# The last sums of a mixture-of-experts layer spread over TensorE, VectorE and GpSimd

**Profiler page.** The page is one execution under the profiler, slowest core; times in us unless marked ns, Lnnn a source line. Parts: engine busy times, 40 slices in busy tenths (PEclk is TensorE's granted clock), DMA queues, the critical chain, the costliest instruction groups (busy, mean ns, idle before and its releaser), DMA issues.

```text
span 127.2 us, 2801 instructions
## 1 busy us (share of the span) xinstructions
PE 112.4 (88%) x851; PEld 87.0 (68%) x855; DVE 97.5 (77%) x476; ACT 61.7 (48%) x170; POOL 58.7 (46%) x82
## 2 busy tenths in 40 slices
PE   6988999999999998999899799999999699999300
PEld 2438885786887776787675557876876599999200
DVE  4797698896699999989899867779453399068982
ACT  2187368567269942335442524455444200681671
POOL 2283144665997410000000687787777882005670
PEclk9999999999999999999999999999999999999995
DMA  3991000000079380000000387455311100792036
GB/s 115 315 358 31 0 0 0 5 0 3 0 253 362 137 268 9 5 0 0 8 0 0 104 215 216 137 142 79 76 41 55 61 11 3 232 327 106 0 122 208
DMA packets 9894, 12.73 MB, mean 100 GB/s; under 512 B 1548, under 2 KB 7310, under 8 KB 9874
## 3 DMA queue, kind: packets, MB, share of 16 engines
q1 hardware_dynamic: 6962, 7.02, 17.4%
q0 software_dynamic: 1504, 3.71, 10.5%
q10 hardware_dynamic: 1408, 1.77, 3.9%
HBM read 7.60 MB, written 5.05 MB: 99 GB/s over the span
## 4 chain that ended last, share of the span: by engine, by line
PE 39%; DVE 22%; DMA 13%; issue 8%; ACT 7%; POOL 6%; ACTq 1%; DVEq 1%; POOLq 0%
DMA y<-ytab 6%; PE bank L1175 6%; DMA ytab<-ye,dst 5%; ACT xn L602 5%; PE bank L1248 5%; PE bank L1253 5%; POOL ytab L553 4%; PE bank L1198 3%; PE bank L1268 3%; PE bank L1207 3%; DMA x_in<-in_L_attn_x 2%; PE bank L1411 2%; PE bank L1222 2%; DVE reached L923 2%; DVE pick L884 2%
## 5 line engine op out<-in xcount | busy, mean ns | idle before, releaser
L474 POOL TENSOR_TENSOR rstd<-var,half 128x4 f32<-128x4 f32 x16 | 17.0, 1060 | 27.7 <-DVE var L757 19.0
L528 POOL DMA_INDIRECT xg<-htab,tok x13 | 13.5, 1036 | 29.0 <-DVE tok L1069 25.1
L658 ACT ACTIVATE gu<-bank 128x256 f32<-128x256 f32 x32 | 13.8, 442 | 18.7 <-PE bank L1253 18.7
L1248 PE MATMUL bank<-hT,w1s 128*128 128x256 f32 x64 | 20.2, 397 | 0.0
L1253 PE MATMUL bank<-hT,w3s 128*128 128x256 f32 x64 | 19.7, 390 | 0.0
L1175 PE MATMUL bank<-idle 128*128 128x512 bf16 x62 | 16.4, 405 | 1.4 <-DVE idle L763 1.3
L1289 PE MATMUL bank<-w2m,gu 128*128 128x128 f32 x128 | 15.1, 277 | 1.1 <-issue 1.1
L553 POOL DMA_INDIRECT ytab<-ye,dst x13 | 14.2, 1095 | 4.0 <-issue 3.0
L1289 PEld LDWEIGHTS bank<-w2m,gu 128*128 128x128 f32 x128 | 14.6, 192 | 1.5 <-issue 1.5
L659 ACT ACTIVATE upc<-bank 128x256 f32<-128x256 f32 x32 | 13.7, 444 | 0.0
L1253 PEld LDWEIGHTS bank<-hT,w3s 128*128 128x128 f32 x64 | 11.5, 190 | 1.3
(11 more groups left out here) (178 smaller groups left out, 216.8 us busy)
## 6 DMA issues: line engine op xcount, KB each, us to landing
ytab<-zeros POOLq DMA_DIRECT2D x8, 256.0 KB, 3.9
htab<-h SPq DMA_DIRECT2D x4, 264.0 KB, 2.8
y<-ytab SPq DMA_DIRECT2D x4, 256.0 KB, 5.2
y<-ytab ACTq DMA_DIRECT2D x4, 256.0 KB, 6.0
out<-x_in SPq DMA_DIRECT2D x3, 256.0 KB, 2.2
cst<-in_constants SPq DMA_DIRECT2D x1, 661.5 KB, 5.8
w1e<-in_L_ffn_ew SPq DMA_DIRECT2D x5, 128.0 KB, 2.8
w3e<-in_L_ffn_ew SPq DMA_DIRECT2D x5, 128.0 KB, 2.9
```

The lines of the kernel that those rows point to most:

```text
L474: g_.tensor_tensor(rstd[k][:, q], var[k][:, q], half[:], ALU.pow).then_inc(s_r[k], 1)
L528: g_.indirect_dma_start(out=xg[:, place, :], out_offset=None, in_=htab[:, :], in_offset=bass.IndirectOffsetOnAxis(ap=rows_at, axis=0), bou ...
L658: s_.activation(gu[:, at, half_], bank[UP_BANK[u]][:, 0:256], ACT.Silu)
L1248: t_.matmul(bank[UP_BANK[u]][:, 0:256], w1s[:, k // HB, 128 * (k % HB):128 * (k % HB) + 128], hT[:, at:at + 256], start=True, stop=True)
```

**Old kernel.**

| What | Value |
|---|---|
| Time, median of 3 runs (lowest to highest) | 130.19 us (129.76 to 130.26) |
| The profiled execution: its own time, its span | 129.08 us, 127.2 us |
| Busy in the span: PE, DVE, ACT, POOL | 88%, 77%, 48%, 46% |
| Last scatter issued; loads of `y` issued (trace) | from 104.30 us; from 107.45 us |
| Granted TensorE clock, mean of the span | 0.986 |
| Chain that ended last: PE, DVE, DMA, ACT, POOL | 39%, 22%, 13%, 7%, 6% |
| First three gathers start at (trace) | 70.16, 71.48, 73.06 us |
| Last operation of VectorE's token lists for the third gather ends (trace) | 72.80 us |

**Reference program.**

```python
def _L0_ffn_ref(x, gate_w, gate_b, ew1, ew3, ew2, sw1, sw3, sw2):
    ...
    idxs, ys = jax.vmap(per_expert)(jnp.arange(n_experts), ew1, ew3, ew2)
    out = jnp.zeros_like(flat).at[idxs.reshape(-1)].add(ys.reshape(-1, Dx))
    shared = jax.vmap(lambda w1, w3, w2: _swiglu(flat, w1, w3, w2))(sw1, sw3, sw2)
    out = out + shared.mean(0)
    return out.reshape(Bx, Tx, Dx)
x = L0_attn_x
x = x + _layernorm(_L0_attn_ref(_layernorm(x, axis=-1)), axis=-1)
x = x + _layernorm(_L0_ffn_ref(_layernorm(x, axis=-1), ...), axis=-1)
```

**Change tried.** VectorE now adds group 0's shared result (from PSUM) and its choices itself, into `y`; TensorE makes no identity matmuls for group 0. GpSimd adds the choices of group 2, ahead of its first `normalise` of this stage. VectorE adds the choices of group 3 behind the statistics of group 1. ScalarE reads group 0 from `y`. TensorE's `sums(1)` comes behind `down_part(3, 2)` as before, with no `sums(0)` ahead. On GpSimd the waits of the gathers on `s_gt` and `s_dst` are left out for the first AHEAD (4) experts, and the wait on `s_hw` is made once, ahead of all gathers.

```diff
+            pool.wait_ge(s_hw, 64)
             last_token, last_result = pool.to_reg(N), pool.to_reg(2 * N - 1)
...
             def gather(j, k):
-                pool.wait_ge(s_gt, j + 1 - AHEAD + START)
-                pool.wait_ge(s_dst, j + 1 - AHEAD + START)
-                pool.wait_ge(s_hw, 64)
+                if j >= AHEAD:
+                    pool.wait_ge(s_gt, j + 1 - AHEAD + START)
+                    pool.wait_ge(s_dst, j + 1 - AHEAD + START)
...
-                pool.wait_ge(s_gt, j + 2 - AHEAD + START)
-                pool.wait_ge(s_dst, j + 2 - AHEAD + START)
-                pool.wait_ge(s_hw, 64)
+                if j + 1 >= AHEAD:
+                    pool.wait_ge(s_gt, j + 2 - AHEAD + START)
+                    pool.wait_ge(s_dst, j + 2 - AHEAD + START)
                 gather_rows(tok[:, 3 * j + 2:3 * j + 3], 3 * k + 2, k)
...
             places(pool, n, scatter_and_gather)
+            q = group(2)
+            pool.wait_ge(s_yl[2], 32)
+            g_.tensor_tensor(y[:, q, :], y[:, q, :], y[:, NT + q.start:NT + q.stop, :], ALU.add).then_inc(s_choices[2], 1)
             for b in range(B):
                 normalise(3, b, True)
...
-                    last = norm(3, t, total[:, t, :], sum_of(t))
+                    last = norm(3, t, total[:, t, :], sum_of(t) if b else y[:, t, :])
...
             def end_stats(b):
-                dv.wait_ge(s_sum, b + 1)
-                stats(3, b, lambda i, t: sum_of(t))
+                dv.wait_ge(s_sum, b + 1) if b else dv.wait_ge(s_first_sum, 1)
+                stats(3, b, lambda i, t: sum_of(t) if b else y[:, t, :])
...
-            add_choices(0), add_choices(1), end_stats(0), add_choices(2), add_choices(3), end_stats(1)
+            def first_sum():
+                q = group(0)
+                dv.wait_ge(s_choices[0], 1)
+                dv.wait_ge(s_sum, 1)
+                v.tensor_tensor(y[:, q, :], bank[SUM_BANK[0]][:, :].rearrange("p (t d) -> p t d", t=4), y[:, q, :],
+                                ALU.add).then_inc(s_first_sum, 1)
+
+            add_choices(0), first_sum(), add_choices(1), end_stats(0), end_stats(1), add_choices(3)
             end_stats(2), end_stats(3), residual(0), residual(1), residual(2)
...
             def sums(g):
-                pe.wait_ge(s_y3, g + 1)
+                pe.wait_ge(s_choices[g], 1)
...
-            downs(0), downs(1), downs(2)
-            down_part(3, 0)
-            sums(0)
-            down_part(3, 1), down_part(3, 2)
+            downs(0).then_inc(s_sum, 1)
+            downs(1), downs(2)
+            down_part(3, 0), down_part(3, 1), down_part(3, 2)
             sums(1)
             down_part(3, 3)
             sums(2), sums(3)
```

More of the change, by code:

```diff
@@ L316, in build @@
         s_yl = [sem(f"y{g}_loaded") for g in range(B)]
-        s_y3 = sem("choices_added")
+        s_choices, s_first_sum = [sem(f"choices{g}_added") for g in range(B)], sem("first_group_summed")
         s_n = sem("number_of_experts_ready")
@@ L1148, in add_choices @@
                 dv.wait_ge(s_yl[b], 32)
-                v.tensor_tensor(y[:, q, :], y[:, q, :], y[:, NT + q.start:NT + q.stop, :], ALU.add).then_inc(s_y3, 1)
-            add_choices(0), add_choices(1), end_stats(0), add_choices(2), add_choices(3), end_stats(1)
+                v.tensor_tensor(y[:, q, :], y[:, q, :], y[:, NT + q.start:NT + q.stop, :],
+                                ALU.add).then_inc(s_choices[b], 1)
+            def first_sum():
[5 more added lines that the diff above has]
+            add_choices(0), first_sum(), add_choices(1), end_stats(0), end_stats(1), add_choices(3)
             end_stats(2), end_stats(3), residual(0), residual(1), residual(2)
@@ L1287, in down @@
             def down(t, k):
-                t_.matmul(sum_of(t),
+                return t_.matmul(sum_of(t),
                           gu[:, SU * (t // 4) + k, 128 * (t % 4):128 * (t % 4) + 128],
-                          w2m[:, k, :], start=t in (0, 4, 8, 12, 14) and k == 0, stop=False)
+                          w2m[:, k, :], start=t in (0, 4, 8, 12, 14) and k == 0, stop=t == 3 and k == SU - 1)
             transpose_h(0)
@@ L1433, in down_part @@
                 for t in range(4 * c, 4 * c + 4):
-                    down(t, k)
+                    last = down(t, k)
+                return last
             def downs(c):
                 for k in range(SU):
-                    down_part(c, k)
+                    last = down_part(c, k)
+                return last
             def sums(g):
-                pe.wait_ge(s_y3, g + 1)
+                pe.wait_ge(s_choices[g], 1)
                 for t in group_tiles(g):
```

**Forecast.** The prediction took VectorE to bound the last stage from 113.64 us on; 0.8 us there plus 0.1 us from gather waits turned 130.19 into 129.3 us, said as 129.4 us with handover losses, between 128.8 and 130.1.

**After the run.** The edit hardly moved the run time (-0.42%).

| Kernel | Median, us | Lowest to highest | Runs |
|---|---|---|---|
| before | 129.41 | 128.92 to 130.26 | 14 |
| after | 128.94 | 128.25 to 129.29 | 14 |

The ratio after to before is 0.9958, with a 95% interval of 0.9938 to 0.9978: the change takes off 0.42%, about 0.5 us. The kernel before has here a median of 129.41 us over 14 runs, which replaces the 130.19 us of its first three; the difference of 0.47 us is the one to explain.

What follows compares the result with a forecast made beforehand.

Steps and rivals of the forecast that it cites:

- VectorE's own sum of group 0 fits into its pause: Last stage: the sum takes 0.7 us within VectorE's 0.91 us wait for group 1's load; first statistics stay near 113.64 us.
- VectorE runs from there nearly without a pause: Last stage from 113.64 us: VectorE is the bound, drops 0.69 us work and 0.34 us waiting; last statistics end near 120.35.
- Second statistics hardly a pause behind the first: Last stage: without group 0's identity matmuls, group 1's end near 115.1 us; its statistics start at 115.2 instead of 116.80 us.
- The addition takes an estimated 1.5 us: GpSimd's addition for group 2: load lands near 114.6 us, addition ends near 116.1 us, in time for TensorE.
- GpSimd beside VectorE: If GpSimd's addition takes 2.5 us or more beside VectorE's traffic, the powers queue and time is 130.7 us; slower: chance 0.09.
- ScalarE makes up the delay of the first power: Last stage: GpSimd's addition delays only the first power, by some 0.8 us; ScalarE's 1.2 us idle ahead of group 1 absorbs it.
- 0.1 us from the gather waits: GpSimd's gathers: shorter waits matter only for the third, which starts 0.26 us behind its tokens; 0.1 us may reach the end.

**Why the prediction was right, and where it was off.**

The forecast was 0.8 us less, 129.4 us with a range of 128.8 to 130.1 us. The kernel took 128.94 us, inside the range. The gain was 0.47 us (ratio 0.9958, interval 0.9938 to 0.9978): the direction was right, the size about half. The best chance, 0.58, stood on faster by over 0.5%; the measured 0.42% falls to "within 0.5%", which had 0.33, though the interval reaches both. That the time fell inside the range is partly luck: the forecast started from 130.19 us, the median of three runs, and over 14 runs the kernel before is at 129.41 us. With the full 0.8 us taken off that, the time would have been 128.6 us, below the range.

**The main cause of the gain** is the new order of the last stage. On one chip, against 129.20 us for the kernel before, the whole change took 128.88 us, the new last stage with the old gather waits 128.86 us, and the shorter gather waits alone 129.13 us. In the kernel before, the statistics of group 1 stood behind two additions and a wait for group 3's load and began 3.16 us after those of group 0. In five profiled executions with the new order and GpSimd's addition (the whole change twice, once with the old gather waits, and twice with the addition held back until VectorE's variance of group 0 is done, one of these with less TensorE work) they began 1.46 to 2.55 us after them.

**The cause of the missing half** is that VectorE, the bound of the stage, does not run without a pause as the forecast had it. It lost 0.46 to 1.08 us in each of those five executions, in one of three places:

- Ahead of group 2's statistics, 0.46 to 0.56 us in three executions. GpSimd's addition of group 2's choices ended at 116.87 to 117.37 us, TensorE's identity matmuls follow it, and VectorE waits for them.
- Ahead of group 1's statistics, 0.88 us in one: TensorE's down projections weren't done.
- In the variance of group 0, an operation on 4 columns, 1.08 us in one: it took 1.24 instead of 0.16 us beside GpSimd's addition. TensorE ended group 1's matmuls only at 115.55 us, so at most some 0.5 us of this was VectorE's to lose.

The runs point to group 2's addition as the largest part. With group 2's choices left out, and so the wait for its load and the addition gone, the kernel took 128.39 us against 129.32 us: 0.93 us less, where the whole change gives 0.3 to 0.5 us. But the two intervals, 0.9898 to 0.9951 and 0.9938 to 0.9978, overlap a little, and the run takes away the wait and the hold-up together. Against the hold-up as the larger part speaks that with the addition held back until the variance is done the kernel was 0.30 us faster than before, like the whole change; its interval, 0.1 to 0.9 us, leaves room for some. And the two executions with the earliest loads (issued at 106.76 and 107.13 us), the second of them close to the median of its kernel (128.85 against 128.94 us), show no wait for group 2 at all. So what each of the three places takes from the median is not shown.

Point by point:

- VectorE's own sum of group 0 fits into its pause: right. The first statistics started 6.37 us behind the issue of the loads, 6.19 us before the change.
- VectorE runs from there nearly without a pause: this is the step that failed, in every one of the five executions, by the 0.46 to 1.08 us above.
- Second statistics hardly a pause behind the first, at 115.2 us: right where the loads come late beside TensorE's down projections (1.46 to 1.47 us from start to start in three executions), wrong where they don't. With loads issued at 106.76 us VectorE waited 0.88 us for TensorE, and with loads issued at 107.13 us it was held by GpSimd's addition. The prediction took one execution's loads as the time of all.
- The addition takes an estimated 1.5 us, ends near 116.1 us, "in time for TensorE": the price was near (1.26 to 1.29 us). The load was taken to land near 114.6 us, 7.15 us after its issue; where nothing else held the addition it began 7.69 to 7.87 us after. In the first profile of the kernel after it still ended at 116.11 us and in time, because the loads were issued 0.32 us sooner than in the kernel before: luck. In the second profile TensorE waited 0.75 us for it, and 0.78 us in the one with the addition held back.
- GpSimd beside VectorE: the prediction had its danger only as an addition of 2.5 us or more. The danger came the other way round, with VectorE as the one held.
- ScalarE makes up the delay of the first power: right. From the start of the last statistics to VectorE's last operation all nine traces take 4.46 to 4.58 us, and the residual of group 2 waits 0.33 to 0.45 us for ScalarE, as it did before (0.33 us).
- 0.1 us from the gather waits: not seen. With them alone the kernel was 0.07 us faster (ratio 0.9995, interval 0.9967 to 1.0023), too coarse for 0.1 us; but the trace shows no path for it. The first gather starts 0.55 us sooner behind its tokens, and the third starts where it did, because it waits for the tokens of the second expert.

What stays open: how often the loads come so early that TensorE or the hold-up costs VectorE time; and why a kernel with the addition held back and the last two parts of group 3's down projection (8 matmuls) left out had a median of 129.49 us, 0.45 us above the one with all its matmuls, although its trace shows the same last stage.

**What to carry to other kernels.**

When work is taken off the busiest engine, ask of each later group when its load lands and what stands between that and the engine, and take the landing from the trace (issue to the first reader that had to wait), not from the spacing of its neighbours. Here it made no measurable difference whether VectorE or GpSimd added group 2's choices (128.94 and 128.88 us): in the second profile of the kernel after, most of the time that VectorE saved came back as a wait of 0.46 us. One profile of each kernel can't judge a gain of half a microsecond when the last stage starts at a time that varies by 1.8 us: measure stretches from the event that varies, look at a second profile of the same kernel, and let medians decide.

**What the hardware showed that was not expected.**

- A VectorE operation on 4 columns took 1.24 us instead of 0.16 us beside an fp32 addition of two SBUF operands on GpSimd (1.29 us), and ended with it. The statistics of 128 columns, from PSUM, took their usual time beside such an addition (4 in 0.88 us, at 115.92 us against 116.11 to 117.37 us in a second profile), and so did the aggregation of them from SBUF (0.38 us). In the other direction GpSimd's power on 4 columns takes 1.00 to 1.06 us beside statistics, and 1.38 to 1.54 us beside a VectorE addition of two SBUF operands.
- ScalarE's four normalised tiles took 1.65 us with `y` in SBUF as source and 1.50 us from PSUM.
- The first 24 matmuls, which keep TensorE busy from 1.27 us on, took 6.69 us in the profile before and 8.02 us in the one after, where they made the first transposes late and moved the token lists by 0.53 us. The diff doesn't touch these matmuls, and over the nine traces of this case they took 6.69 to 8.20 us. It doesn't explain why the two spans are nearly equal: the loads of `y` were issued at 107.13 us in the kernel after, sooner than the 107.45 us before, and from there to VectorE's last operation it took 16.96 against 16.77 us. The stretches 4 to 6.5 us, before and then after (length, then busy us of PE, PEld, which is TensorE's weight load, DVE, ACT and POOL with their instructions, granted clock, DMA share, GB/s):

```profile
4.00:6.50 2.50, 2.50 (x13) 1.07 (x11) 2.40 (x18) 0.00 (x0) 0.97 (x1) 1.00 0.99 296
```

```profile
4.00:6.50 2.50, 2.50 (x7) 0.88 (x6) 2.40 (x16) 0.00 (x0) 0.80 (x1) 1.00 0.97 285
```

TensorE is busy throughout in both, and does 13 matmuls in one and 7 in the other. The granted clock reads 1.00, the 2.4 GHz level, in both, so this column doesn't show the difference; the count does.
